# A weight's low part moved from the MLP's step 7 to its step 1, and VectorE's pair sums written over the squares

**Profiler page.** How to read it: one execution, slowest core, us unless ns; L and a number is a source line. 1 busy time by engine, 2 the same in 40 slices (tenths; PEclk the granted TensorE clock), 3 DMA queues, 4 the chain that set the end, 5 groups by cost and what they waited for, 6 DMA issues and landing times.

```text
span 315.3 us, 3948 instructions; the slowest of 8 cores (312.4 to 315.3 us)
## 1 busy us (share of the span) xinstructions
PE 300.7 (95%) x1484; PEld 199.5 (63%) x1484; DVE 226.1 (72%) x301; ACT 173.1 (55%) x251; POOL 159.9 (51%) x97
## 2 busy tenths in 40 slices
PE   8899999999999999999999999999997999999990
PEld 7754454555547884454555447888785888888860
DVE  0599895997689997796668748994895698522252
ACT  1578856247677503264654565717896965444410
POOL 1033759878990006446567450766384819990000
PEclk9999999999999999999999999999998899999997
DMA  6998800000040427400000005600000000041017
GB/s 175 276 353 295 232 14 1 2 0 0 2 133 0 133 70 196 137 3 0 0 2 0 2 1 193 202 6 0 0 0 3 0 0 2 0 200 68 2 52 214
DMA packets 10259, 23.41 MB, mean 74 GB/s; under 512 B 1024, under 2 KB 3200, under 8 KB 9856
## 3 DMA queue, kind: packets, MB, share of 16 engines
q1 hardware_dynamic: 10240, 23.15, 23.9%
HBM read 18.96 MB, written 4.19 MB: 73 GB/s over the span
## 4 chain that ended last, share of the span: by engine, by line
PE 83%; ACT 5%; DMA 4%; POOL 3%; DVE 1%; SPq 1%; DVEq 1%; issue 1%
PE ring L98 22%; PE ring L100 22%; PE ring L99 22%; DMA tokens<-in_x 4%; PE qv_bank L100 2%; PE qv_bank L98 2%; PE qv_bank L99 2%; PE ring L1437 2%; PE ring L1324 2%; PE qv_bank L1354 1%; POOL total L573 1%; PE norm_bank L98 1%; ACT ring L740 1%; PE norm_bank L100 1%; PE norm_bank L99 1%; PE norm_bank L1241 1%
## 5 line engine op out<-in xcount | busy, mean ns | idle before, releaser
L98 PE MATMUL ring<-wq_hi,xn_hi 128*128 128x512 f16 x120 | 45.5, 379 | 1.1 <-POOL xn_lo L480 0.5
L99 PE MATMUL ring<-wq_lo,xn_hi 128*128 128x512 f16 x120 | 45.5, 379 | 0.0
L100 PE MATMUL ring<-wq_hi,xn_lo 128*128 128x512 f16 x120 | 45.5, 379 | 0.0
L1084 DVE TENSOR_TENSOR h_lo<-ring,h_hi 128x512 fp32r<-128x512 f32 x32 | 22.1, 689 | 31.5 <-PE qv_bank L100 20.3
L740 ACT ACTIVATE ring<-ring,fc1b 128x512 f32<-128x512 f32 x32 | 21.1, 660 | 31.0 <-PE ring L100 31.0
L460 POOL TENSOR_TENSOR vn_lo<-vn,vn_hi 128x512 f16<-128x512 f32 x16 | 19.4, 1213 | 25.6 <-ACT vn_hi L591 25.6
L1007 DVE SCALAR_TENSOR_TENSOR w<-fc_staged,interp_taps,w 128x512 f32<-128x512 f32 x24 | 25.0, 1041 | 0.5
L98 PE MATMUL ring<-ek_hi,mt 128*128 128x512 f32 x64 | 25.3, 395 | 0.0
L98 PE MATMUL ring<-ll_hi,w_hi 128*128 128x512 f32 x64 | 25.3, 395 | 0.0
L99 PE MATMUL ring<-ll_lo,w_hi 128*128 128x512 f32 x64 | 25.1, 393 | 0.0
L100 PE MATMUL ring<-ll_hi,w_lo 128*128 128x512 f32 x64 | 25.1, 393 | 0.0
(11 more groups left out here) (212 smaller groups left out, 789.1 us busy)
## 6 DMA issues: line engine op xcount, KB each, us to landing
fc_staged<-in_fc_rows SPq DMA_DIRECT2D x8, 1024.0 KB, 7.2
out_dram<-tokens SPq DMA_DIRECT2D x8, 512.0 KB, 3.2
tokens<-in_x SPq DMA_DIRECT2D x4, 512.0 KB, 12.8
tokens<-in_x SPq DMA_DIRECT2D x1, 2048.0 KB, 19.0
w<-in_fc_t SPq DMA_DIRECT2D x1, 2048.0 KB, 7.7
staged<-in_wqkv_t SPq DMA_DIRECT2D x2, 512.0 KB, 7.3
staged_v<-in_wqkv_t SPq DMA_DIRECT2D x1, 1024.0 KB, 10.6
staged<-in_wqkv_t SPq DMA_DIRECT2D x1, 1024.0 KB, 13.9
```

The source lines that it names most:

```text
L98: nc.tensor.matmul(out, a_hi, b_hi, start=start, stop=False, skip_group_check=skip)
L99: nc.tensor.matmul(out, a_hi, b_lo, start=False, stop=False, skip_group_check=skip)
L100: return nc.tensor.matmul(out, a_lo, b_hi, start=False, stop=stop, skip_group_check=skip)
L1084: tt(h_lo[:, i % RING, :], hbank[i % RING], h_hi[:, i % RING, :].bitcast(F32), ALU.subtract).then_inc(h_lo_r.sem, 1)
```

**Old kernel.**

- time, median of 3 runs: 317.48 us (316.41 to 364.05)
- the profiled execution: its time: 317.1 us
- its span on the slowest core: 315.3 us (all cores 312.4 to 315.3)
- busy: TensorE, VectorE, ScalarE, GpSimd: 95%, 72%, 55%, 51%
- share of TensorE in the chain that ended last: 83%
- other waits of TensorE: 1.5 us for `qv`, 1.1 us for `early`: in the first 40 us, granted clock 1.00 in every stretch read there
- 249 to 252 us: 15 matmuls started, granted clock 1.00
- `fc1(10)`'s last matmul, the variance's first: start at 239.15 us for 0.39 us; at 241.27 us

**Computes.**

```python
x = x + conv(_ln_c(x), w_qkv, w_proj, b_proj)        # attention block
t = _to_tokens(x)                                    # tokens x 512 channels
t = t + ffn(_ln_t(t), fc1_w, fc1_b, fc2_w, fc2_b)

def _ln_t(v, eps=1e-5):                              # over the 512 channels of a token
    m = jnp.mean(v, axis=-1, keepdims=True)
    s = jnp.var(v, axis=-1, keepdims=True)
    return (v - m) / jnp.sqrt(s + eps)

def ffn(x, ...):                                     # b = 16 images, 1024 tokens
    ll, lh, hl, hh = _haar_dwt2(x)
    h = gelu(einsum('bfc,hc->bfh', _interp_linear_last(ll, c), fc1_w) + fc1_b)   # 2048 hidden
    ll_new = einsum('bfh,oh->bfo', h, fc2_w) + fc2_b
    return _haar_idwt2(ll_new, lh, hl, hh)
```

**Modification.**

`w2_low(1)`, VectorE's subtraction that makes the low part of the second half of `fc2`'s weights (128 x 2048 elements), is issued in step 1 of the MLP instead of step 7. In step 7 VectorE adds the four blocks of squares of the second half of image 1's tokens. It now writes the first sum over the squares instead of into `pair_sum`, and counts on a semaphore of its own, so it no longer waits for GpSimd, which adds the squares of the first half by way of `pair_sum`. ScalarE waits for both semaphores.

```diff
-MLP_W1_HIGH, MLP_W2_HIGH, MLP_W2_LOW = (3, 5), 1, 7
+MLP_W1_HIGH, MLP_W2_HIGH, MLP_W2_LOW = (3, 5), 1, 1
...
+        self.sq_added_b = sem("second_squares_added")
...
                 if i == MLP_SQ_SPLIT:
 
-                    act.wait_ge(t1.sq_added, 4)
+                    act.wait_ge(t1.sq_added, 2)
+                    act.wait_ge(t1.sq_added_b, 2)
                     act.wait_ge(t1.mean, 2)
...
                     dve.wait_ge(t1.squared, 4)
-                    dve.wait_ge(t1.sq_added, 2)
-                    tt(pair_sum[:, :, :], sq_t1[1][:, 0:2, :], sq_t1[1][:, 2:4, :], ALU.add).then_inc(t1.sq_added, 1)
-                    dve.wait_ge(t1.sq_added, 3)
-                    tt(total_b, pair_sum[:, 0, :], pair_sum[:, 1, :], ALU.add).then_inc(t1.sq_added, 1)
+                    tt(sq_t1[1][:, 0:2, :], sq_t1[1][:, 0:2, :], sq_t1[1][:, 2:4, :], ALU.add).then_inc(t1.sq_added_b, 1)
+                    dve.wait_ge(t1.sq_added_b, 1)
+                    tt(total_b, sq_t1[1][:, 0, :], sq_t1[1][:, 1, :], ALU.add).then_inc(t1.sq_added_b, 1)
                 if i == MLP_SQ_SPLIT:
                     for h in range(2):
-                        dve.wait_ge(t1.sq_added, 5 + h)
+                        dve.wait_ge(t1.sq_added, 3 + h)
```

**Forecast.** TensorE was taken to bound the kernel, busy 95% of the span. 317.5 - 3.3 (variance's wait and slow clock) + 0.8 (longer wait for the token sum) = 315.0 us, range 313.4 to 316.9.

**Effect.** The kernel now needs 0.54% less time.

The changed kernel takes 315.86 us (median of 7 runs, 314.08 to 315.98) beside 317.33 us for the kernel before on the same chip. The ratio is 0.9946, with a 95% interval of 0.9923 to 0.9969: faster by 1.7 us, with 1.0 to 2.4 us in the interval. 315.0 us was forecast. Single runs of over 350 us, in which cores of one die ran slower (364.05 us for the kernel before, and others in the experiments), are left out of every ratio. The medians differ by 1.5 us only; the means of the runs in the ratio, 317.15 and 315.43 us, differ by 1.7.

The account below looks back on a forecast made before the run.

Parts of the forecast that it names:

- The variance wait goes: Ahead of the variance of image 1, TensorE's 1.7 us wait for VectorE's low part of the squares' sum disappears.
- The mean wait grows: Ahead of the mean, TensorE's 0.2 us wait for the token sum's low part becomes 1.0 us: plus 0.8 us.
- No fall of the clock behind the mean wait: Behind the 1.0 us wait for the token sum's low part, TensorE's clock was expected to stay up, costing nothing more.
- The clock's fall counted in full: Behind the wait for the variance the clock falls to 0.50; twelve matmuls lose about 1.6 us, most likely regained.
- the slow stretch: Twelve matmuls behind the variance, at a granted clock of 0.50, lose about 1.6 us; most likely gone after the change.
- The two terms: At the variance: TensorE's wait of 1.7 us and about 1.6 us lost at the lower clock, 3.3 us together.
- The pair sum's price: On VectorE, with squares ready near 235.0 us, the pair sums end near 237.0; the first was counted at 1.23 us.

**Why the direction was right and the gain smaller than forecast.**

**The cause.** A gain of 2.5 us was forecast, and 1.7 came (ratio 0.9946). The change gains because a subtraction of 128 x 2048 elements no longer stands ahead of the squares' sums on VectorE. With the move alone the kernel took 315.61 us beside 317.55 (ratio 0.9951), and the MLP's stretch, from the first `fc1` matmul to TensorE's last, went from 92.35 to 91.17 us on the cores whose clock didn't fall. With the pair sums alone it took 317.05 us (ratio 0.9985, interval to 1.0005) and the stretch 92.15. Both together give 315.86 us beside 317.33, and a stretch of 90.97 us. So the move is worth 1.2 us of stretch and the semaphore with its buffer 0.2, whether the subtraction is moved or not.

**The variance wait goes: right.** Ahead of the variance TensorE waited 1.72 to 1.74 us for the low part of the squares' sum on every core; it waits 0 now. It really cost more than the idle time shown: the matmul behind it started 2.11 us after the one before where 0.23 is the usual distance, and the four variance matmuls span 0.15 us more from the first to the last start (0.85 against 0.70). That is 2.0 us, of which the forecast had 1.7.

**The mean wait grows: right.** VectorE now makes the weight's low part before the token sum's, so TensorE was to wait 0.8 us more ahead of the mean. Measured was 0.21 to 0.88 us, plus 0.67, on seven cores. The two distances and this wait together explain the stretch: -1.88 - 0.15 + 0.67 = -1.36 us, measured -1.38. With the subtraction in step 9 instead, the mean wait was back at 0.20 and TensorE passed the variance 0.67 us earlier: the loss is real.

**No fall of the clock behind the mean wait: right.** The granted clock stayed 1.00 behind waits of 0.88 to 0.89 us, and of 1.30 us, on all eight cores of the changed kernel.

**The clock's fall counted in full: the step that failed.** The prediction took 1.6 us for the slow stretch behind the variance wait, from the slowest core, and booked it as if the whole kernel paid it. The fall happened on 3 of 16 cores of the kernel before, always behind the same wait, and left the stretch 1.3 us longer there (93.60, 93.63 and 93.67 against 92.35). On the slowest core as profiled the stretch went from 93.60 to 90.98 us, -2.6, close to the forecast sum of -2.5; on the thirteen others it was -1.4. The time is that of the slowest core, and without the fall other cores stood right behind it: core 4 spanned 315.2 us beside 315.3, with its clock at 1.00 behind the wait. The spans of all cores in all runs that the ratios use say the same. With the move alone a core's span fell by 1.27 us on the mean (313.92 to 312.65) and the slowest core's by 1.55, where the stretch without falls gives 1.18. With the subtraction in step 9 it was 0.80 and 0.85 beside 0.85 of stretch. So 0 to 0.4 us is left for the fall, with 0.2 to 0.3 us of noise, not 1.6, and the measured 1.7 us lies between the two sums.

**The two terms nearly cancel on that core, by luck.** The wait was taken 0.3 us too small (1.7 for 2.0). The clock's price was 0.3 too large in the end: on core 5 the nine distances between matmul starts from 242.58 to 246.23 us sum to 3.65 us where 2.05 is usual, the 1.6 of the forecast, but 0.3 came back 6 us later. There the cores at full clock pause ahead of an `fc2` matmul, and the late core doesn't. Core 4, then core 5 of the kernel before:

```profile
251.49 0.39 PE L100 MATMUL ring<-ll_hi,w_lo 128*128 128x512 f32 x1
251.91 0.50 PE L98 MATMUL ring<-h_hi,w_hi 128*128 128x512 f32 x1
252.25 0.39 PE L99 MATMUL ring<-h_lo,w_hi 128*128 128x512 f32 x1
```

```profile
251.91 0.39 PE L100 MATMUL ring<-ll_hi,w_lo 128*128 128x512 f32 x1
252.13 0.39 PE L98 MATMUL ring<-h_hi,w_hi 128*128 128x512 f32 x1
252.36 0.39 PE L99 MATMUL ring<-h_lo,w_hi 128*128 128x512 f32 x1
```

That the slow stretch itself came out at 1.6 is luck too: the prediction took twelve matmuls at 3/9 us each instead of 3/15, by counts that include matmuls already running. By their starts they stood 0.43 us apart instead of 0.23, and about eight were slow, not twelve.

**The pair sum's price: missed, without harm.** The prediction counted VectorE's first pair sum at 1.23 us; it took 1.83 beside GpSimd's total. The slack swallowed it: the second low part is ready at 243.09 us, and the matmul that waits for it starts at 243.25, behind others that keep TensorE busy until then. That leaves 0.16 us to spare.

**What stays open.** Why the clock fell on those 3 cores and not on the other 13 isn't settled. Waits of 1.53 us ahead of the variance (pair sums alone) and of 1.25 to 1.30 us ahead of `fc2(8)` (subtraction in step 9) were followed by a fall on none of eight cores each, but at 3 in 16 that proves nothing about the length.

**What to carry to other kernels.**

Read a clock fall on every core before you put its price into a sum; the slowest core may be slow by just that fall. When work is moved on an in-order engine, find the next result that TensorE takes from that engine at the new place, and what GpSimd does at that time: steps 7, 1 and 9 each brought TensorE a wait, of 1.7 us, of 0.9 (0.2 of it were there before) and of 1.3. Taking away a semaphore between VectorE and GpSimd gained little here, 0.2 us where 1.25 us of waiting was listed, for both engines read SBUF and then waited for each other inside the instructions.

**What the runs showed of the hardware.**

VectorE's additions and subtractions of two SBUF tensors and GpSimd's take turns. The same subtraction on VectorE takes 2.28 us alone, 2.81 in step 7 and 3.73 in step 9 (there GpSimd's first channel pair ends at 246.11 us, and 246.11 + 2.28 = 248.39 against 248.25 measured); the same total on GpSimd 1.29 alone and 3.22 behind the subtraction. If the later one starts only when the earlier one has ended, then the pair sum of the changed kernel ends at 237.94 + 1.29 + 1.23 = 240.46 us (measured 240.32), that of the kernel with the pair sums alone at 240.51 + 1.23 = 241.74 (measured 241.59), and in that kernel GpSimd's total at 236.54 + 2.82 + 1.29 = 240.65 (measured 240.51): each time, the subtraction in step 9 too, 0.14 to 0.15 us later than measured, so the later one is blocked nearly to the end of the earlier one. The centring of the tokens, which reads one operand from PSUM, took the same 1.21 us for each of its four operations in the changed kernel, whether GpSimd added beside them or not.

The Trainium skill, SBUF — State Buffer, section "Who interferes with whom", says that a VectorE instruction with two SBUF inputs contends with a GpSimd instruction that reads SBUF. The Trainium skill, the same page, section "Summary: rules for kernel authors", says that the second of the two to issue blocks fully until the first finishes. The traces agree but for the 0.14 to 0.15 us, with the sums just given.

One of the eight cores of the changed kernel had a mean wait of 1.30 us instead of 0.88 for the same reason. On core 5 the operation ahead of the moved subtraction, a tap (a multiply and add that builds a weight), took 1.71 us, where it took 0.74 on core 7, for it started at 219.64 us while GpSimd was adding the token sum until 220.79:

```profile
213.86 6.93 POOL L566 TENSOR_TENSOR pair_sum<-pair_sum,tokens 128x1024 f32<-128x1024 f32 x2 [2.61 <-DVE tokens L1045]
...
219.64 1.71 DVE L1009 SCALAR_TENSOR_TENSOR w<-fc_staged,interp_taps,w 128x512 f32<-128x512 f32 x1
221.27 2.28 DVE L1018 TENSOR_TENSOR w_lo<-w,w_hi 128x2048 fp32r<-128x2048 f32 x1
```
